# First-layer head of a fused attention and mixture-of-experts kernel: output add, moments, weight halves and turns in another order

**Trace summary.** One profiled execution on the slowest core, in us unless ns is written; L12 is line 12 of the kernel. 1 busy time (PEld: TensorE's weight loads), 2 busy tenths in 40 slices (PEclk: granted clock), 3 DMA queues, 4 the chain that ended last, 5 costly groups with the idle time before them and its releaser, 6 DMA issues.

```text
span 414.5 us, 9760 instructions
## 1 busy us (share of the span) xinstructions
PE 371.4 (90%) x3299; PEld 312.4 (75%) x3299; DVE 305.0 (74%) x891; ACT 252.1 (61%) x764; POOL 159.3 (38%) x252
## 2 busy tenths in 40 slices
PE   2969897989899799999999999999999898997897
PEld 1656776958798688888888888888888675677586
DVE  3368945746852788888888888898887876779573
ACT  1655573244466786768776876778676775860413
POOL 3274475672811423543265334642333126211200
PEclk9968998899999999999999999999999999999999
DMA  5940210133342000000000073000000000000003
GB/s 173 305 165 2 71 47 32 40 114 99 102 111 73 21 8 25 13 14 13 14 22 16 7 287 152 16 12 4 1 2 2 0 2 2 2 0 2 0 4 101
DMA packets 20831, 21.48 MB, mean 52 GB/s; under 512 B 2952, under 2 KB 18416, under 8 KB 20272
## 3 DMA queue, kind: packets, MB, share of 16 engines
q1 hardware_dynamic: 19248, 17.73, 13.8%
q0 software_dynamic: 1536, 3.15, 2.6%
HBM read 15.17 MB, written 5.70 MB: 50 GB/s over the span
## 4 chain that ended last, share of the span: by engine, by line
PE 65%; ACT 13%; DVE 12%; issue 7%; DMA 2%; SPq 1%; POOL 1%; DVEq 0%; ACTq 0%
PE ps L665 54%; ACT pb L1425 9%; PE ps L932 6%; DVE qk L1871 1%; DVE qk L1955 1%; SPq L356 1%; ACT xng L1308 1%; DMA bv0r<-in_bv 1%; PE ps L726 1%; DVE xs L1623 1%; DVE xs L1751 1%; DMA xload<-xd 1%; PE ps L780 1%; ACT pb L1277 1%; DVE xng L1568 1%
## 5 line engine op out<-in xcount | busy, mean ns | idle before, releaser
L1425 ACT ACTIVATE pb<-ps,nmax 128x128 f32<-128x128 f32 x256 | 78.5, 395 | 1.8 <-DVE nmax L1839 1.8
L497 POOL TENSOR_TENSOR rstd<-var,neghalf 128x4 f32<-128x4 f32 x25 | 25.9, 1037 | 133.4 <-DVE var L1562 133.4
L1839 DVE TENSOR_REDUCE nmax<-ps 128x4 f32<-128x512 f32 x64 | 41.3, 686 | 10.1 <-PE ps L665 10.1
L1862 DVE TENSOR_TENSOR pb<-pb,psums 128x512 f32<-128x512 f32 x64 | 44.7, 698 | 2.2
L1417 ACT COPY pb<-ps 128x512 f32<-128x512 f32 x48 | 26.6, 589 | 29.4 <-PE ps L932 29.4
L665 PE MATMUL ps<-w,hid 128*128 128x128 f32 (+1 forms) x252 | 36.7, 287 | 0.6 <-issue 0.5
L665 PE MATMUL ps<-pb,v 128*64 128x128 f32 x512 | 35.0, 279 | 1.5 <-DVE pb L1846 1.4
L932 PE MATMUL ps<-ident,pb 128*128 128x128 f32 x256 | 35.2, 280 | 0.5 <-DVE pb L1862 0.5
L529 POOL DMA_INDIRECT shifted<-yd,topiD x24 | 27.0, 1124 | 20.1 <-DMA yd<-hid 14.3
L665 PEld LDWEIGHTS ps<-w,hid 128*128 128x128 f32 x252 | 33.1, 201 | 1.6 <-issue 1.2
L665 PEld LDWEIGHTS ps<-pb,v 128*64 128x64 f32 x512 | 27.4, 136 | 7.2 <-issue 3.5
(11 more groups left out here) (297 smaller groups left out, 951.4 us busy)
## 6 DMA issues: line engine op xcount, KB each, us to landing
w<-in_W SPq DMA_DIRECT2D x2, 1024.0 KB, 9.0
ewis<-in_ewi SPq DMA_DIRECT2D x1, 2048.0 KB
ewos<-in_ewo SPq DMA_DIRECT2D x1, 2048.0 KB
xload<-xd SPq DMA_DIRECT2D x31, 64.0 KB, 2.0
yd<-hid SPq DMA_DIRECT2D x15, 128.0 KB, 1.8
xs<-in_x SPq DMA_DIRECT2D x4, 256.0 KB, 6.2
out_x<-xs SPq DMA_DIRECT2D x4, 256.0 KB, 2.9
ctx_all<-in_ctxT SPq DMA_DIRECT2D x4, 192.0 KB, 7.8
```

The source lines that it names most:

```text
L497: pool.tensor_tensor(rstd[:], var[:], neghalf[:], ALU.pow).then_inc(sem("ln_rstd"), 1)
L1425: last = act.activation(prob[2 * u + a][:, h, :], ps[2 + a][:, h, :], ACT.Exp, bias=nmax[2 * u + a][:, h:h + 1], accum_out=psums[2 * u + a ...
L1839: dve.tensor_reduce(nmax[2 * u + a][:], ps[2 + a][:], AX.X, ALU.max, negate=True)\
L1862: dve.tensor_tensor(prob[k][:], prob[k][:], stretch(psums[k][:].unsqueeze(2), 2, P), ALU.mult)\
```

**Starting point.**

- median of 3 runs: 414.21 us (414.21 to 414.25)
- the profiled execution's own time: 416.24 us
- its span in the profile: 414.5 us
- busy in the span: PE, DVE, ACT, POOL: 371.4, 305.0, 252.1, 159.3 us
- chain that ended last, by engine: PE 65%, ACT 13%, DVE 12%, issue 7%
- PE busy in the first five of 40 slices, tenths: 2, 9, 6, 9, 8
- granted TensorE clock in the same slices, tenths: 9, 9, 6, 8, 9

**Computes.**

```python
x = x + xattn0(layernorm(x), ctx_768, Wq, bq, Wk, bk, Wv, bv)   # one head, width 128, softmax over 128 keys
x = x + ffn0(layernorm(x), Wg, W1, W2)                          # 8 experts, 128 -> 256 -> 128, relu, best 2 weighted
x = x + xattn1(layernorm(x), ctx_768, ...)                      # 16 heads
x = x + ffn1(layernorm(x), ...)                                 # 8 experts, 128 -> 512 -> 128, selu, best 2
```

**Modification.** VectorE adds the first group's attention output (`a_add(0)`) and takes its moments ahead of the second group's maxima (`a_max(1)`), which now stand between these moments and the scaling. GpSimd makes `w1l` in four parts of two experts where it made two of four, and TensorE waits for each part at the expert that reads it. TensorE turns the first group (`b_transpose(0)`) ahead of `a_transpose(1)`, and `a_attend(1)` now follows the first two hidden products. ScalarE's copy for that product (`a_copy_pT(1)`) follows the copies of the turned first group.

```diff
--- before.py
+++ after.py
@@ -547,24 +547,26 @@
 
             chain = Chain(pool, "pool")
             pool.wait_ge(sem("filled"), 3)
-            def low_half(n):
-
-                half = slice(E8 // 2 * n, E8 // 2 * (n + 1))
-                pool.wait_ge(sem("B_w1h"), n + 1)
-                pool.tensor_tensor(w1l[:, half, :, :], w1[:, half, :, :], w1h[:, half, :, :].bitcast(F32), ALU.subtract)\
+            def low_quarter(n):
+
+                some = slice(2 * n, 2 * n + 2)
+                pool.wait_ge(sem("B_w1h"), n // 2 + 1)
+                pool.tensor_tensor(w1l[:, some, :, :], w1[:, some, :, :], w1h[:, some, :, :].bitcast(F32), ALU.subtract)\
                     .then_inc(sem("B_w1l"), 1)
 
             power(0)
             pre_bias(0)
             power(1)
-            low_half(0)
+            low_quarter(0)
             power_act(2, 0)
             pre_bias(1)
             power(3)
+            low_quarter(1)
             expert_constants()
             power(4)
             pre_bias(2)
-            low_half(1)
+            low_quarter(2)
+            low_quarter(3)
             power_act(5, 1)
             dispatch_constants()
             pre_bias(3)
@@ -754,8 +756,8 @@
                 g, e = E // E8, E % E8
                 if e == 0:
                     pe.wait_ge(sem("B_xTl"), g + 1)
-                if E == E8 // 2:
-                    pe.wait_ge(sem("B_w1l"), 2)
+                if E % 2 == 0:
+                    pe.wait_ge(sem("B_w1l"), E // 2 + 1)
                 wait(pe, "B_relu", F0 * (E - 1) + f + 1)
                 mm_parts(ps[f], (w1h[:, e, f, :], w1l[:, e, f, :]), (xTh[:], xTl[:])).then_inc(sem("B_h"), 1)
 
@@ -839,14 +841,13 @@
             a_v(1)
             a_attend(0)
             a_scores(1)
+            b_transpose(0)
             a_transpose(1)
-            a_attend(1)
-            b_transpose(0)
             b_logits(0)
             pe.wait_ge(sem("w2_in"), 16)
-            pe.wait_ge(sem("B_w1l"), 1)
             hidden(0, 0)
             hidden(0, 1)
+            a_attend(1)
             a_k(2)
             a_turn_x(2)
             a_v(2)
@@ -1342,9 +1343,9 @@
             a_copy_v(1)
             act.copy(w1h[:, E8 // 2:E8, :, :], w1[:, E8 // 2:E8, :, :]).then_inc(sem("B_w1h"), 1)
             a_exp(1)
-            a_copy_pT(1)
             b_copy_xT(0)
             b_copy_xTh(0)
+            a_copy_pT(1)
             a_scale(2)
             relu(0, 0)
             a_copy_k(2)
@@ -1624,10 +1625,13 @@
                                                     ALU.mult, ALU.add)
                 link(last)
 
-            def b_norm(n):
+            def b_norm(n, between=None):
                 dve.wait_ge(sem("A_tr"), n + 1)
                 dve.wait_ge(sem("ln_rstd"), 3 + n)
-                layer_norm(group(n, xnB(n)), "B_ln", 3 + n)
+                moments(group(n, xnB(n)), 3 + n)
+                if between:
+                    between()
+                scale(group(n, xnB(n)), "B_ln", 3 + n)
 
             def b_moments(n):
                 dve.wait_ge(sem("ln_rstd"), 4 + n)
@@ -1759,9 +1763,8 @@
             a_norm(1)
             a_max(0)
             a_moments(2)
-            a_max(1)
             a_add(0)
-            b_norm(0)
+            b_norm(0, lambda: a_max(1))
             b_split_xT(0)
             a_add(1)
             b_shift(0)
```

**Predicted.** A chain of waits between engines bounds the kernel up to 40 us, then almost nothing on it idles to 85 us. The second turn 3.6 us later gives 417.8 us; weighed with a possible clock fall, 418.8, range 416.2 to 422.0.

**Outcome.** Slower: a run takes 2.0% more time than it did.

The changed kernel took 423.47 us (median of 4 runs, 421.68 to 423.81) against 414.23 us (4 runs, 414.21 to 414.64): 9.2 us more, a ratio of 1.020 with a 95% interval of 1.0175 to 1.0226. It is slower, and the time lies above the upper end of the predicted range, 422.0.

A forecast was written before the change was run, and what follows sets the result against it.

The forecast's parts named there:

- The direction and the chain: Whole kernel: slower, chance 0.88; a later second attention product delays the second group's add, moments, power, scaling and turn.
- the first group would gain little: First group's scaling: ends near 27.3 us instead of 27.6, first hidden product starts some 0.4 us sooner.
- This term: Second group's turn on TensorE: comes 3.6 us later, near 43.0 us, giving 417.8 us.
- the price of the clock: TensorE after 43 us: if its clock falls again after nearly 4 us idle, up to 3 us more.
- what that turn loses stays lost: From the second group's turn to 85 us: almost nothing on the chain idles, so its delay remains.
- the base: Starting time of the forecast's sum: the median of the kernel before, 414.2 us.
- the long second scaling: Second group's scaling on VectorE: 4.17 us beside GpSimd's add and w1l, against 1.11 us alone.
- The rival: Set up for the experiments: new VectorE order and w1l quarters delay second group's maxima and exponentials over 2 us; no chance given.

**Why the time rose more than predicted.**

The main cause of the outcome is one moved line: the second group's attention product on TensorE behind the first two hidden products. The kernel before with that move alone took 423.20 us against 416.08 in the same series (ratio 1.019, 1.012 to 1.026), and the whole change, in another series, has 1.020 (1.0175 to 1.0226).

**The direction and the chain were right.** The prediction said that the first group would gain little, since a quarter of w1l on GpSimd lies over its scaling; that the product would end about 34.7 us and the second add start at 34.8 instead of 31.04; and that moments, power and blocked scaling would follow in the same order to a turn near 43.0. Measured: first hidden product at 31.09 instead of 31.32, product finished at 35.3, second add at 35.40, turn at 43.56 instead of 39.37. This term was set at 3.6 us and measured 4.2. Of the missing 0.6 us most lies in the product itself, which took 1.51 us where 1.1, its length at full clock, had been put: the clock had not come back yet.

**The step that failed is the price of the clock: "if it falls again, work after 43 us costs up to 3 us more", of which the forecast took 1 us.** The fall did come, and it cost 3.2 us in the trace. TensorE was idle for 3.35 us ahead of the turn, about a microsecond after it resumed the granted clock stood at 0.5 of full, that is 1.2 GHz instead of 2.4, and the stretch from 44.7 to 51.4 us has a mean of 0.52. Between turn and third add the delay grew from 4.2 to 7.4 us, and that is the 3.2 us. That the fall needed the gap was shown by filling it: with twelve unused matmuls in the gap the clock stayed at 1.00, the third add was 3.8 us late instead of 7.4, and the kernel took 420.17 us, 4.1 more than before in its series. The trace of the kernel before had shown the like: a gap of 2.3 us at 22 us, then 0.5 until 34 us. The forecast's own sum had a gap of nearly 4 us, and still priced the fall as a possibility. That it would come was likely but not certain: as said below, gaps of 2.0 us went either way, and with the move alone a fall behind a gap of 3.37 us cost 1.4 us.

**The second failed step is "what that turn loses stays lost", and with it the base.** With the two terms at their measured size the sum is 414.2 + 4.2 + 3.2 = 421.6 us, still 1.9 below the median. The forecast added its terms to the median of 414.2 us, while its rows came from an execution of 416.24 us. In that trace the clock falls a second time, from 68.5 to 74.8 us (mean 0.51). The changed kernel's trace has no fall there, and its delay shrinks from 7.4 to 4.6 us. It has another one from 99.7 to 103 us, behind a wait for the first scattered chunk that is 0.9 us longer than before, and by 108 us the delay is 7.0 again; it is 7.1 at the end. A sum of 4.2 and 3.2 us on 416.24 us would come out at 423.6, near the measured 423.47, but by luck: 2.9 us that come back and 2.4 us that are lost anew nearly cancel.

The medians differ by 9.2 us and not by 7.1. In the series of the experiments the kernel before ran from 412.1 us of span at a mean clock of 0.991 to 416.4 us at 0.975, with the same program. That the missing 2 us are stretches like that at 68.5 us, which the runs near 414 us do not have, is inferred from these clocks; no run near 414 us was traced. In that series the kernel before had a median of 416.08 us, and the move alone cost 7.1 us.

**What was right about GpSimd.** The prediction took the long second scaling (4.17 us, against 1.11 alone) for work blocked by GpSimd's add and w1l. With two quarters of w1l moved away from it, it took 2.05 us and the turn came 2.8 us sooner than with the change (0.8 us of it lay ahead of the scaling already). The time fell only to 419.65 us, as the quarters then blocked a cast and a comparison of the second group's routing, 1.23 us each instead of about 0.2. The Trainium skill, in "SBUF — State Buffer", section "Who interferes with whom", says that copies, casts and `tensor_scalar` can enter two-port modes, in which whichever of VectorE and GpSimd issues first holds the shared ports for its whole instruction, and that a VectorE operation with both inputs in SBUF contends with a GpSimd instruction that reads SBUF. The trace agrees: the two quarters ran from 47.12 to 49.61 us, and the cast and the comparison, begun at 47.20 and 48.47, each ended within about 0.1 us of the end of a quarter.

**The rival fell.** That the maxima of the second group, now 2.3 us later on VectorE, were the cause would have left the kernel with the move alone at the time of before. With the product put ahead of the hidden products instead, and all else changed, the kernel took 419.50 us (ratio 1.011), and its second turn was 1.8 us late instead of 4.2. So the greater part hangs on the place of that product. In that trace the operand of the product was ready at 30.18 us, 0.6 us before TensorE came to it, and the second add began 0.1 us after it ended, so this part of the delay also came from TensorE's order and not from VectorE's. How the last 1% of the time divides was not measured.

**What to carry to other kernels.**

In a queue worked strictly in order, ask of each instruction that is pushed back who waits for it on another engine: here 2.7 us of matmuls were put ahead of a product of 1.5 us that began another group's chain, and that chain was the one that mattered. When a change opens a gap on TensorE longer than one after which the clock fell in the same trace, put the fall into the sum at what it costs (here 3.2 us in one trace, 1.4 in another) and the case without it into the range. And take the sum's base from the run that the rows come from, or expect the difference between that run and the median in the range.

**What the runs showed of the hardware.**

- Gaps and the clock: the length of a gap alone did not decide. After 2.3 us of idleness at 22 us (kernel before), 3.35 us at 40 (changed) and 3.37 us (move alone) TensorE's clock went to half; after 1.40 us and 2.00 us (at 39 us, the kernels with later quarters and with the earlier product) it did not. Ahead of the fourth group's turn all six traces have a gap of 2.01 to 2.03 us. In the kernel before, the clock was at half with that turn; with the earlier product, the filled gap and the later quarters it fell 1.2 to 3.2 us after the turn began; in the changed kernel and with the move alone it stayed at full.
- How long it stayed down: 6.7 us after the gap at 40 us (changed), 10 us after that at 22 (kernel before), 3.3 us from 99.7 us (changed). 512-column matmuls started every 0.43 us at half clock (31.66 to 32.09) and every 0.23 us at full (38.72 to 38.95), both in the changed kernel. The Trainium skill, "TensorE: Matmul & The Clock Gate", section "Wait — 56ns, not 53.3ns?", gives 426.7 and 215.7 ns for them. The first agrees; at full clock the spacing here is some 14 ns longer.
- The same gap need not cost the same: after nearly equal gaps of 3.35 and 3.37 us the delay grew by 3.2 us up to the third add in the changed kernel's trace, and by 1.4 us in that of the product's move alone (third add at 52.97 us, turn at 43.59). There the clock fell sooner, before the turn, and also came back sooner. Whether this makes the spread of its runs, 421.2 to 425.1 us, is not shown.
- Small operations of VectorE were blocked as long as large ones: a cast of 128x32 took 1.23 us beside a 128x512 subtraction of GpSimd that takes 1.27. Cutting GpSimd's instruction in half shortened the longest single wait (a tile's scaling took up to 2.44 us beside the 128x1024 subtraction, up to 1.33 beside the 128x512 ones), but two halves back to back blocked two VectorE instructions in a row.
